# Attention part of a graph kernel: masks made in a group every second key tile, GpSimd's sums behind the group, a shorter chain of row maxima

## The chip, the cores and the metric

The kernel runs on one core of a Trainium2 chip. Its five engines run their own instruction streams and meet at semaphores: TensorE (PE, with its weight loads PEld) multiplies, VectorE (DVE) and ScalarE (ACT) work element by element, GpSimd (POOL) does too, but reads and writes only SBUF, and SyncE (SP) issues DMAs. The metric is the device time of one launch in microseconds (us). Three runs of the kernel before took 3218.46, 3224.15 and 3226.76 us; the median is 3224.15 us.

## The reference, cut to what matters

Four layers on a graph of 4096 nodes with 128 features, each followed by a residual sum and a layer norm. The first three (a two-way message passing MLP, a GRU, a graph convolution) are products of a 4096 x 4096 adjacency matrix with the features; the change does not touch them. The fourth is masked attention with four heads of 32 columns:

```python
q = (x @ Wq + bq).reshape(n, H, C); k = ...; v = ...
attn = jnp.einsum('nhc,mhc->hnm', q, k) / np.float32(np.sqrt(C))
mask = adj == 0.0
neg = jnp.where(mask[None], -jnp.inf, attn)
m = jnp.max(neg, axis=-1, keepdims=True)
e = jnp.where(mask[None], 0.0, jnp.exp(neg - jnp.where(all_inf, 0.0, m)))
denom = jnp.sum(e, axis=-1, keepdims=True)
out = jnp.einsum('hnm,mhc->hnc', e / denom, v)      # denom == 0 becomes 1
x_r = x @ Ws + bs
beta = sigmoid(concat([out, x_r, out - x_r]) @ Wb)
x = layernorm(x + beta * x_r + (1 - beta) * out)
```

So each query row needs its true masked maximum before its exponentials, their sum, and their product with the values.

## The kernel before, in words

The first part (lines 185 to 661) computes the three matrix layers. The second part is the attention, and all of the change lies there. It works on 8 chunks c of 512 query columns, and in a chunk on 32 key tiles t of 128 keys. For each key tile and each of the 4 heads PE adds a mask into a PSUM bank by a matmul with the identity (L1043), adds the scores on top (L1045), and ACT takes the exponential into the SBUF tile `E` (L949). PE then multiplies the exponentials of tile t-1 with the values (`sum_values`, L1054). For the denominators GpSimd first adds the exponentials of two key tiles in place, 2 instructions of 128x1024 (L880), and PE multiplies the sum with ones (`count_pair`, L1065); the count of key tiles 2q and 2q+1 is in PE's stream at key tile 2q+3. `E` has three slots before: two for even key tiles, one for odd ones.

Beside this, as fillers, PE and DVE prepare the next chunk: `side_order` writes out by hand, per key tile, up to 6 side items. A `score` item is one matmul of 128 queries with 512 keys (L1010) into one of 4 PSUM banks, which DVE reads by one instruction that adds the query mask and takes the maximum (`masked`, L1170, with `maxima`). A chunk has 128 of them, 32 for each of 4 query tiles. After each 32 DVE reduces the maxima of the query tile (`row_maxima`, L1204 to L1209) and PE transposes them (item `maximum`, L1015). PE is at most 4 side items ahead of DVE. The items `logit` and `turn` and the functions `divide`, `mix` and `finish_norm` finish the chunk before.

DVE makes two kinds of masks from adjacency rows that SP loads into two buffers each: `mask_t` (L1143), one for two key tiles, at each even key tile; and `mask_q` (L1148), a quarter of a query tile's mask, after each eighth `score` item, wherever that stands. Each engine runs its stream in the order written; PE, ACT and SP loop over the middle chunks, DVE and GpSimd are unrolled. Before chunk 0 the side items for it run alone.

In what follows pair n of a chunk (n from 1 to 16) is the stretch from PE's `sum_values` of key tile 2n-2 to that of key tile 2n. A pair has 8 heads' scores, two `sum_values`, one `count_pair` and about 10 side items.

Of the kernel before, what the change touches and what calls it, by code (L numbers as in the profile page):

```python
# [76 lines left out]
def graph_kernel(nc, x, adj, adj_t, weights, bias_cols, bias_rows, wq_rep, wk_rep, bq_rep, bk_rep,  # L77
                 wv, ws_perm, wb_cols, out):
    ctx = ExitStack()
    with ctx:  # L80
# [586 lines left out]
        E = sb("E", [P, 3, HEADS * CHUNK])  # L667
# [62 lines left out]
        DIVIDE_AT, LOGIT_AT, GATE_AT, MIX_AT, XR_AT, TURN_AT, NORM_AT = 3, 8, 9, 11, 12, 14, 16  # L730
# [58 lines left out]
        with nc.Block() as block:  # L789

            @block.sync
            def _(sp):
# [7 lines left out]
                def load_q(c, t, quarter):  # L800

                    at_least(sp, mask_q_ready, 4 * (QT * c + t) + quarter - 1)
                    row = (QT * c + t) * P
                    rows_ = slice(row, row + P) if isinstance(c, int) else bass.ds(row, P)
# [539 lines left out]
```

## Time and profile before

| What | Value |
|---|---|
| median of three runs | 3224.15 us (3218.46 to 3226.76) |
| span of the profiled execution, first to last instruction | 3220.3 us |
| PE busy in the span | 2998.1 us (93%) |
| DVE busy | 2646.0 us (82%) |
| ACT busy | 1740.7 us (54%) |
| POOL busy | 1488.8 us (46%) |
| mean granted TensorE clock | 0.960 of full |

The profile tells of one execution. What lies around its span is not recorded; the span is 3.9 us below the median of the runs. The attention part goes from about 1690 us to the end; the chunks' loop starts at 1855 us and the last chunk, which prepares no other, at 3068.7 us. Busy shares are averages over parts with different limits, so the attention part is read by stretches of two key tiles.

### The profile page before, as it was taken

What the parts mean: (1) busy time and instruction counts of PE and PEld (TensorE: products, weight loads), DVE (VectorE), ACT (ScalarE), POOL (GpSimd) and SP (SyncE); (2) the same over time, 40 slices, a digit from 0 to 9 for tenths busy, and PEclk for the clock granted to TensorE, in tenths of its full rate; (3) what the DMA queues carried; (4) which work ended last, traced back from release to release, by engine and by line L of the source; (5) the groups of instructions that cost most, each with busy time, mean ns of one, the idle gap of its engine ahead of it and who ended that gap; (6) DMA issues with size and microseconds to landing.
All of it is one profiled execution on the core that took longest, in us unless ns stands there. A gap on an engine that the chain in (4) does not pass through costs nothing. (4 is left out here: it accounts for less than half of the span.)

```text
span 3220.3 us, 41843 instructions
## 1 busy us (share of the span) xinstructions
PE 2998.1 (93%) x13536; PEld 1826.0 (57%) x13536; DVE 2646.0 (82%) x3764; ACT 1740.7 (54%) x1877; POOL 1488.8 (46%) x823
## 2 busy tenths in 40 slices
PE   7999999999999999899997899998989998999997
PEld 6788887878777767678774433333333333333332
DVE  6888887888888867888888989897979797988931
ACT  5666666666666566566653044544444444444454
POOL 4555554455543434355432044454445444444454
PEclk9999999999999999999998599999999999999998
DMA  9999998999988867699971233332323232242211
GB/s 362 354 345 350 340 335 316 339 353 332 341 312 314 288 243 285 213 345 354 331 278 49 95 111 99 100 108 86 111 82 109 86 108 93 79 131 83 82 56 43
DMA packets 134504, 679.71 MB, mean 211 GB/s; under 512 B 13088, under 2 KB 18592, under 8 KB 68768
## 3 DMA queue, kind: packets, MB, share of 16 engines
q1 hardware_dynamic: 132640, 675.33, 58.9%
q8 instruction: 125, 2.05, 0.3%
q10 hardware_dynamic: 1664, 1.72, 0.2%
q14 instruction: 75, 0.61, 0.1%
HBM read 674.90 MB, written 2.10 MB: 210 GB/s over the span
## 5 line engine op out<-in xcount | busy, mean ns | idle before, releaser
L550 DVE TENSOR_TENSOR adj_lo<-raw,adj_hi 128x2048 fp32r<-128x2048 f32 x512 | 1197.9, 2360 | 248.0 <-ACT adj_hi L370 239.4
L370 ACT ACTIVATE adj_hi<-raw 128x2048 fp32r<-128x2048 f32 x512 | 977.8, 1916 | 486.5 <-DMA raw<-adj_t_dram 318.8
L880 POOL TENSOR_TENSOR E<-E 128x1024 f32<-128x1024 f32 x256 | 632.0, 2489 | 802.0 <-PE psum L1054 802.0
L949 ACT ACTIVATE E<-psum 128x512 f32<-128x512 f32 x1024 | 579.9, 596 | 665.0 <-PE psum L1045 651.0
L1170 DVE CUSTOM_DVE_ANT_0 masked<-psum,mask_q 128x512 bf16<-128x512 f32 x1024 | 648.9, 685 | 48.6 <-PE psum L1010 43.5
L450 PE MATMUL psum<-adj_hi,x_hi 128*128 128x512 f32 x2048 | 587.0, 409 | 41.3 <-POOL x_lo L333 20.6
L1045 PE MATMUL psum<-QB,K 98*128 98x512 f32 x1024 | 572.8, 593 | 0.0
L457 PE MATMUL psum<-adj_lo,x_hi 128*128 128x512 f32 x2048 | 555.5, 393 | 15.5 <-DVE adj_lo L550 15.0
L453 PE MATMUL psum<-adj_hi,x_lo 128*128 128x512 f32 x2048 | 558.4, 395 | 4.2 <-issue 4.2
L1010 PE MATMUL psum<-K,QA 96*128 96x512 f32 x1024 | 442.6, 484 | 46.4 <-DVE maxima L1170 34.6
L450 PEld LDWEIGHTS psum<-adj_hi,x_hi 128*128 128x128 f32 x2048 | 385.4, 191 | 151.5 <-issue 39.1
L457 PEld LDWEIGHTS psum<-adj_lo,x_hi 128*128 128x128 f32 x2048 | 385.4, 189 | 109.3 <-DVE adj_lo L550 29.2
L453 PEld LDWEIGHTS psum<-adj_hi,x_lo 128*128 128x128 f32 x2048 | 391.8, 191 | 89.0 <-issue 4.7
L1043 PE MATMUL psum<-mask_t,ident_b 128*128 128x512 bf16 x1024 | 406.1, 397 | 9.9 <-ACT E L949 9.7
L1010 PEld LDWEIGHTS psum<-K,QA 96*128 96x128 f32 x1024 | 200.6, 201 | 357.8 <-DVE maxima L1170 253.0
L331 POOL CAST x_hi<-U 128x256 fp32r<-128x256 f32 x128 | 166.0, 1297 | 362.4 <-PE psum L457 360.9
L1054 PE MATMUL psum<-E,values 128*32 128x512 f32 x2048 | 284.6, 629 | 0.0
L1043 PEld LDWEIGHTS psum<-mask_t,ident_b 128*128 128x128 bf16 x1024 | 100.6, 98 | 314.8 <-issue 174.5
L331 POOL CAST x_hi<-V 128x256 fp32r<-128x256 f32 x96 | 141.2, 1470 | 271.5 <-PE psum L457 271.2
L1143 DVE TENSOR_SCALAR mask_t<-raw_t 128x1024 bf16<-128x1024 f32 x128 | 181.4, 1418 | 103.2 <-PE psum L1045 97.2
L333 POOL TENSOR_TENSOR x_lo<-U,x_hi 128x256 fp32r<-128x256 f32 x128 | 212.6, 1661 | 18.9 <-POOL x_hi L331 0.4
L1045 PEld LDWEIGHTS psum<-QB,K 98*128 98x128 f32 x1024 | 209.8, 205 | 11.5 <-issue 11.0
(141 smaller groups left out, 2019.6 us busy)
## 6 DMA issues: line engine op xcount, KB each, us to landing
raw<-adj_t_dram SPq DMA_DIRECT2D x448, 1024.0 KB, 7.0
raw<-adj_dram SPq DMA_DIRECT2D x64, 1024.0 KB, 7.1
raw_q<-adj_dram SPq DMA_DIRECT2D x128, 512.0 KB, 3.6
raw_t<-adj_t_dram SPq DMA_DIRECT2D x128, 512.0 KB, 4.2
out_dram<-y SPq DMA_DIRECT2D x8, 256.0 KB, 2.5
w_sb<-weights_dram ACTq DMA_DIRECT2D x1, 960.0 KB, 8.9
X<-x_dram SPq DMA_DIRECT2D x1, 256.0 KB, 3.2
rows<-bias_rows_dram ACTq DMA_DIRECT2D x3, 64.0 KB, 11.3
```

Source lines behind the costliest of these rows:

```text
L331: pool.tensor_copy(x_hi[:, slots, :], source[:, n:n + 2, :]).then_inc(stage_hi, 1)
L370: act.activation(adj_hi[:, slot, :], raw[:, slot, :], ACT.Copy, **sums)\
L450: nc.tensor.matmul(accumulator(hs, b), x_hi[:, slot, :], adj_hi[:, slot, b * BANK:(b + 1) * BANK], start=first, stop=False)
L453: nc.tensor.matmul(accumulator(hs, b), x_lo[:, slot, :], adj_hi[:, slot, b * BANK:(b + 1) * BANK], start=False, stop=False)
L457: mm = nc.tensor.matmul(accumulator(hs, b), x_hi[:, slot, :], adj_lo[:, slot, b * BANK:(b + 1) * BANK], start=False, stop=final)
L550: nc.vector.tensor_tensor(adj_lo[:, slot, :], raw[:, slot, :], adj_hi[:, slot, :].bitcast(F32), ALU.subtract)\
L880: pool.tensor_tensor(E[:, q % 2, part_], E[:, q % 2, part_], E[:, 2, part_], ALU.add)\
L949: act.activation(E[:, exp_slot(t), h * CHUNK:(h + 1) * CHUNK], bank(h % 2), ACT.Exp)\
L1010: mm = nc.tensor.matmul(dst, QA[0:96, h, t * P:(t + 1) * P], K[0:96, h, kc * CHUNK:(kc + 1) * CHUNK], start=True, stop=True)
L1043: nc.tensor.matmul(bank(h % 2), ident_b[:, :], mask_t[:, (t // 2) % 2, t % 2, :], start=True, stop=False)
L1045: nc.tensor.matmul(bank(h % 2), K[0:98, h, t * P:(t + 1) * P], QB[0:98, h, :], start=False, stop=True).then_inc(scores_done, 1)
L1170: nc.vector.tensor_tensor_reduce(out=masked[:, j % 4, :], in0=src, in1=mask_q[:, t % 2, kc * CHUNK:(kc + 1) * CHUNK], scale=1.0, scalar=-3e38,
```

## The change

`E` gets a fourth slot, so that even and odd key tiles have two each; ACT's waits for the odd slot move back by one pair. DVE's work at an even key tile is put in one group ahead of the side items: first what finishes the chunk before (`divide`, `mix`, `finish_norm`, whose key tiles change from 3 to 6, 11 and 16 to 4, 5, 6, 8, then 12, then 16), then `mask_t`, then one quarter of `mask_q`, for a query tile that comes later than before. SP loads in the same order. GpSimd's sums of pair q, which before waited for the exponentials and `summed` alone, now also wait until the masks of the group at key tile 2q+2 are made. GpSimd's reciprocal root for the layer norm moves ahead of the sums of its pair. The chain of row maxima loses two of its five steps: the maximum's floor is -1e28, so the step that reset masked-out rows is gone, and the negated maximum is written where it is needed instead of being copied there.

```diff
-        E = sb("E", [P, 3, HEADS * CHUNK])
+        E = sb("E", [P, 4, HEADS * CHUNK])
...
-        DIVIDE_AT, LOGIT_AT, GATE_AT, MIX_AT, XR_AT, TURN_AT, NORM_AT = 3, 8, 9, 11, 12, 14, 16
+        DIVIDE_AT, LOGIT_AT, GATE_AT, MIX_AT, XR_AT, TURN_AT, NORM_AT = (4, 5, 6, 8), 9, 10, 12, 13, 14, 16
...
-            return (t // 2) % 2 if t % 2 == 0 else 2
+            return 2 * (t % 2) + (t // 2) % 2
+
+        def quarter_of(c, i):
+
+            tile = QT * (c + 1) + 1 + i // 4
+            return (tile, i % 4) if not isinstance(c, int) or tile < NT else None
...
-                        for item in order[t]:
-
-                            if item[0] == "score" and item[3] == KC - 1:
-                                if item[1] + 1 < QT:
-                                    load_q(c + 1, item[1] + 1, item[2])
-                                elif more:
-                                    load_q(c + 2, 0, item[2])
+                        if t % 2 == 0 and with_prep and quarter_of(c, t // 2):
+                            load_q(*quarter_of(c, t // 2))
...
+                        if c > 0 and 2 * q == TURN_AT:
+                            rsqrt(pool, LAST_NORMS + 2 + c - 1, QT)
                         for hp in range(2):
                             part_ = slice(2 * hp * CHUNK, 2 * (hp + 1) * CHUNK)

                             pool.wait_ge(exp_done, HEADS * (NT * c + 2 * q + 1) + 2 * hp + 2)
                             pool.wait_ge(summed, NT * c + 2 * q + 1)
-                            pool.tensor_tensor(E[:, q % 2, part_], E[:, q % 2, part_], E[:, 2, part_], ALU.add)\
+
+                            pool.wait_ge(mask_t_ready, min(PAIRS * c + q + 3, PAIRS * NC))
+                            pool.wait_ge(mask_q_ready, min(4 * (QT * (c + 1) + 1) + q + 2, 4 * NT))
+                            pool.tensor_tensor(E[:, q % 2, part_], E[:, q % 2, part_], E[:, 2 + q % 2, part_], ALU.add)\
                                 .then_inc(pair_added, 1)
-                        if c > 0 and 2 * q == TURN_AT:
-                            rsqrt(pool, LAST_NORMS + 2 + c - 1, QT)
...
-                                at_least(act, summed, NT * c + t - 1)
+                                at_least(act, summed, NT * c + t - 3)
                             if t % 2 == 1 and h % 2 == 0:
-                                at_least(act, pair_added, 2 * (PAIRS * c + q - 1) + h // 2 + 1)
+                                at_least(act, pair_added, 2 * (PAIRS * c + q - 2) + h // 2 + 1)
...
-                        if kc == KC - 1 and QT * c + t + 1 < NT:
-
-                            make_mask_q(*divmod(QT * c + t + 1, QT), h)
+                        if kc == KC - 1 and isinstance(c, int) and c == 0:
+
+                            make_mask_q(t + 1, h)
...
                     chain.link(nc.vector.tensor_reduce(row_max[:, :], maxima[:, :, :], AX.X, ALU.max))
-                    chain.link(nc.vector.scalar_tensor_tensor(row_max[:, :], row_max[:, :], -BIG / 10, row_max[:, :],
-                                                              op0=ALU.is_gt, op1=ALU.mult))
-                    chain.link(nc.vector.tensor_scalar(minus_hi[:, :], row_max[:, :], -1.0, None, ALU.mult))
-                    chain.link(nc.vector.tensor_copy(spread[:, :, 96], minus_hi[:, :].bitcast(F32)))
-                    nc.vector.scalar_tensor_tensor(spread[:, :, 97], row_max[:, :], -1.0, minus_hi[:, :].bitcast(F32),
+                    chain.link(nc.vector.tensor_scalar(spread[:, :, 96].bitcast(F32R), row_max[:, :], -1.0, None,
+                                                       ALU.mult))
+                    nc.vector.scalar_tensor_tensor(spread[:, :, 97], row_max[:, :], -1.0, spread[:, :, 96],
                                                    op0=ALU.mult, op1=ALU.subtract).then_inc(spread_ready, 1)
...
-                        if t % 2 == 0 and t + 2 < NT:
-                            make_mask_t(c, t // 2 + 1)
-                        elif t % 2 == 0 and with_prep:
-                            make_mask_t(c + 1, 0)
-                        if with_finish and DIVIDE_AT <= t < DIVIDE_AT + QT:
-                            divide(c - 1, t - DIVIDE_AT)
+
+                        if with_finish and t in DIVIDE_AT:
+                            divide(c - 1, DIVIDE_AT.index(t))
                         if with_finish and t == MIX_AT:
                             mix(c - 1)
...
                         if with_finish and t == NORM_AT:
                             finish_norm(c - 1)
+                        if t % 2 == 0 and t + 2 < NT:
+                            make_mask_t(c, t // 2 + 1)
+                        elif t % 2 == 0 and with_prep:
+                            make_mask_t(c + 1, 0)
+                        if t % 2 == 0 and with_prep and quarter_of(c, t // 2):
+                            make_mask_q(*quarter_of(c, t // 2))
                         j = sides(order[t], c, base, j)
...
-    nc = bacc.Bacc("TRN2", target_bir_lowering=False, num_devices=1)
+    nc = bacc.Bacc("TRN2", target_bir_lowering=False, num_devices=1, dynamic_dma_scratch_size=1024)
```

The last line frees SBUF for the larger `E`. Three places of the instruction streams show what moves. The names are those of the program; a line that says `ISA masked,maxima` is the reading of one `score` item.

GpSimd's stream in a middle chunk, with the semaphores that each instruction waits for, before:

```order
L851 COPY xc<-V 128x512 [waits side_done]
L880 TENSOR_TENSOR E<-E 128x1024 [waits summed,exp_done] x14
L131 TENSOR_TENSOR norm_rstd<-norm_ve,minus_half 128x4 [waits variance_ready]
L880 TENSOR_TENSOR E<-E 128x1024 [waits summed,exp_done] x18
L851 COPY xc<-V 128x512 [waits side_done]
```

and after:

```order
L848 COPY xc<-V 128x512 [waits side_done]
L882 TENSOR_TENSOR E<-E 128x1024 [waits mask_t_ready,mask_q_ready,summed,exp_done] x12
L131 TENSOR_TENSOR norm_rstd<-norm_ve,minus_half 128x4 [waits variance_ready]
L882 TENSOR_TENSOR E<-E 128x1024 [waits mask_t_ready,mask_q_ready,summed,exp_done] x20
L848 COPY xc<-V 128x512 [waits side_done]
```

Each sum has two more semaphores to wait for, and the reciprocal root stands one pair earlier.

VectorE's stream at the end of a chunk (key tiles 29 to 31, then the first items of the next chunk; `minus_hi` and `spread` carry the negated maxima, `xt` is the next chunk's input), before:

```order
L1148 TENSOR_SCALAR mask_q<-raw_q 128x1024
L1204 TENSOR_REDUCE row_max<-maxima 128x4
L1205 SCALAR_TENSOR_TENSOR row_max<-row_max 128x4
L1207 TENSOR_SCALAR minus_hi<-row_max 128x4
L1208 COPY spread<-minus_hi 128x4
L1209 SCALAR_TENSOR_TENSOR spread<-row_max,minus_hi 128x4
L1143 TENSOR_SCALAR mask_t<-raw_t 128x1024
L1181 CAST QA<-psum 2x4x128
L1143 TENSOR_SCALAR mask_t<-raw_t 128x1024
L1157 COPY xt<-psum 128x512
```

and after:

```order
L1204 TENSOR_REDUCE row_max<-maxima 128x4
L1205 TENSOR_SCALAR spread<-row_max 128x4
L1207 SCALAR_TENSOR_TENSOR spread<-row_max,spread 128x4
L1143 TENSOR_SCALAR mask_t<-raw_t 128x1024
L1148 TENSOR_SCALAR mask_q<-raw_q 128x1024
L1181 CAST QA<-psum 2x4x128
L1143 TENSOR_SCALAR mask_t<-raw_t 128x1024
L1148 TENSOR_SCALAR mask_q<-raw_q 128x1024
L1157 COPY xt<-psum 128x512
```

The quarter of `mask_q` ahead of the chain is gone, the chain has three steps, and each `mask_t` has a quarter of `mask_q` behind it.

VectorE's stream where the chunk before is mixed, before (key tile 11, between the items of key tiles 10 and 11):

```order
L1170 ISA maxima 128x1
L1233 TENSOR_TENSOR xr<-xr,att 128x512
L1235 TENSOR_TENSOR xr<-xr,beta 128x512
L1236 TENSOR_TENSOR mixed<-xr,att 128x512
L1256 COPY xr<-xr_next 128x512
L1170 ISA masked,maxima<-psum,mask_q 128x512
```

and after (key tile 12):

```order
L1170 ISA maxima 128x1
L1231 TENSOR_TENSOR xr<-xr,att 128x512
L1233 TENSOR_TENSOR xr<-xr,beta 128x512
L1234 TENSOR_TENSOR mixed<-xr,att 128x512
L1251 COPY xr<-xr_next 128x512
L1143 TENSOR_SCALAR mask_t<-raw_t 128x1024
L1148 TENSOR_SCALAR mask_q<-raw_q 128x1024
L1170 ISA masked,maxima<-psum,mask_q 128x512
```

The four steps now stand in one group with the two masks, and the sums of GpSimd wait for its end.

## Rows read from the trace of the kernel before

**Rows 1.** The page, part 1: busy time of each engine in the span.

```profile
PE 2998.1 (93%) x13536; PEld 1826.0 (57%) x13536; DVE 2646.0 (82%) x3764; ACT 1740.7 (54%) x1877; POOL 1488.8 (46%) x823
```

**Rows 2.** Groups of instructions, attention part: count | busy us, mean ns | idle before.

```profile
L1170 DVE CUSTOM_DVE_ANT_0 masked<-psum,mask_q 128x512 bf16<-128x512 f32 x1024 | 648.9, 685 | 48.6 <-PE psum L1010 43.5
...
L1143 DVE TENSOR_SCALAR mask_t<-raw_t 128x1024 bf16<-128x1024 f32 x128 | 181.4, 1418 | 103.2 <-PE psum L1045 97.2 <-DMA raw_t<-adj_t_dram 5.5 <-issue 0.3
L1148 DVE TENSOR_SCALAR mask_q<-raw_q 128x1024 bf16<-128x1024 f32 x128 | 159.8, 1248 | 2.0 <-DMA raw_q<-adj_dram 2.0
```

**Rows 3.** Single lines, 1855 to 3220 us: ns min/median/max, first and last start.

```profile
L880 POOL TENSOR_TENSOR E<-E x256: 2327/2377/2847, 1869.6 to 3193.8; 128x1024 f32<-128x1024 f32 x128
L1143 DVE TENSOR_SCALAR mask_t<-raw_t x128: 680/1243/2861, 1855.0 to 3175.3; 128x1024 bf16<-128x1024 f32 x128
L1205 DVE SCALAR_TENSOR_TENSOR row_max<-row_max x28: 161/164/2135, 1901.9 to 3056.5; 128x4 f32<-128x4 f32 x28
L1226 DVE RECIPROCAL denom<-denom x32: 939/947/953, 2040.5 to 3202.5; 128x128 f32<-128x128 f32 x32
L1235 DVE TENSOR_TENSOR xr<-xr,beta x8: 691/691/2271, 2082.8 to 3210.2; 128x512 f32<-128x512 f32 x8
L1256 DVE COPY xr<-xr_next x8: 421/2478/2481, 1915.0 to 3114.2; 128x512 f32<-128x512 f32 x8
```

**Rows 4.** Order of time, pair 3 of a chunk: start, length, engine, line, what.

```profile
2402.39 1.07 PE L1054 MATMUL psum<-E,values 128*32 128x512 f32 x8
...
2403.64 4.72 POOL L880 TENSOR_TENSOR E<-E 128x1024 f32<-128x1024 f32 x2 [3.88 <-PE psum L1054]
...
2404.05 1.06 PE L1065 MATMUL psum<-E,ones 128*32 128x512 f32 x8
...
2406.20 2.71 DVE L1143 TENSOR_SCALAR mask_t<-raw_t 128x1024 bf16<-128x1024 f32 x1
```

**Rows 5.** Waits, 1800 to 3150 us: total, times, longest.

```profile
PEld psum L1010 <- DVE maxima L1170: 230.8, 317, 2.1
```

**Rows 6.** Busy time by stretch: length, engines' busy (instructions), PEclk, DMA share, GB/s.

```profile
2402.39:2413.99 11.60, 10.56 (x51) 3.94 (x50) 11.53 (x26) 4.66 (x9) 4.72 (x2) 0.99 0.35 99
2413.99:2426.51 12.52, 12.52 (x54) 4.80 (x53) 10.50 (x31) 4.47 (x8) 4.69 (x2) 0.88 0.47 154
2436.47:2447.82 11.35, 9.93 (x50) 3.76 (x50) 11.21 (x24) 4.55 (x9) 5.09 (x2) 1.00 0.24 84
2447.82:2458.71 10.89, 9.78 (x53) 4.03 (x52) 10.13 (x30) 4.65 (x9) 5.17 (x2) 1.00 0.04 15
2458.71:2470.31 11.60, 9.80 (x50) 3.75 (x49) 11.42 (x30) 4.47 (x8) 6.13 (x3) 1.00 0.12 27
2470.31:2490.59 20.28, 19.78 (x105) 8.19 (x104) 19.91 (x46) 9.12 (x17) 10.32 (x4) 1.00 0.60 205
2490.59:2500.23 9.64, 9.64 (x52) 3.95 (x51) 9.07 (x23) 4.56 (x9) 4.72 (x2) 1.00 0.18 57
2500.23:2530.00 29.77, 29.64 (x154) 12.06 (x153) 29.10 (x70) 13.46 (x25) 14.59 (x6) 1.00 0.35 119
2530.00:2543.09 13.09, 9.10 (x46) 3.37 (x45) 7.74 (x12) 4.48 (x9) 4.89 (x2) 0.87 0.28 93
2543.09:2558.56 15.47, 11.89 (x57) 4.68 (x56) 5.68 (x11) 9.20 (x15) 4.66 (x2) 1.00 0.24 72
3122.26:3129.83 7.57, 7.35 (x45) 2.77 (x44) 3.14 (x14) 4.34 (x9) 4.70 (x2) 1.00 0.00 0
```

**Rows 7.** Order of time at a chunk's end, pair 15, columns as in rows 4.

```profile
2354.85 2.11 DVE L1205 SCALAR_TENSOR_TENSOR row_max<-row_max 128x4 f32<-128x4 f32 x1
...
2356.99 2.27 DVE L1207 TENSOR_SCALAR minus_hi<-row_max 128x4 fp32r<-128x4 f32 x1
...
2359.72 1.09 PE L1015 MATMUL psum<-ident,spread 128*98 128x128 f32 x4 [3.70 <-DVE spread L1209]
```

**Rows 8.** The page, part 6: DMA issues, count, size, us from issue to landing.

```profile
raw_t<-adj_t_dram SPq DMA_DIRECT2D x128, 512.0 KB, 4.2
```

More of the change, by code:

```diff
@@ L727, in graph_kernel @@
         FINISH = 2
-        DIVIDE_AT, LOGIT_AT, GATE_AT, MIX_AT, XR_AT, TURN_AT, NORM_AT = 3, 8, 9, 11, 12, 14, 16
+        DIVIDE_AT, LOGIT_AT, GATE_AT, MIX_AT, XR_AT, TURN_AT, NORM_AT = (4, 5, 6, 8), 9, 10, 12, 13, 14, 16
         def bank(b):
             return psum[:, b * BANK:(b + 1) * BANK]
-        assert TURN_AT % 2 == 0
+        assert TURN_AT % 2 == MIX_AT % 2 == NORM_AT % 2 == DIVIDE_AT[0] % 2 == DIVIDE_AT[-1] % 2 == 0
+        FLOOR = -1e28
         LAST_NORMS = 10
@@ L765, in side_order @@
                 while rest:
-                    busy = {1: 2, DIVIDE_AT: 2, LOGIT_AT: 1, MIX_AT: 2, XR_AT: 1, TURN_AT: 2, NORM_AT: 1}
+                    busy = {1: 2, DIVIDE_AT[0]: 2, LOGIT_AT: 1, MIX_AT: 2, XR_AT: 1, TURN_AT: 2, NORM_AT: 1}
                     count = (4 if t % 2 == 0 else 6) - busy.get(t, 0)
@@ L798, in load_t, with load_q, body @@
                     sp.dma_start(raw_t[:, j % 2, :, :], src).then_inc(raw_t_in[j % 2], 16)
[L800 to L804, printed above, removed]
+                def load_q(tile, quarter):
+                    at_least(sp, mask_q_ready, 4 * tile + quarter - 1)
+                    row = tile * P
+                    rows_ = slice(row, row + P) if isinstance(row, int) else bass.ds(row, P)
                     sp.dma_start(raw_q[:, quarter % 2, :], adj[rows_, quarter * 2 * CHUNK:(quarter + 1) * 2 * CHUNK])\
                         .then_inc(raw_q_in[quarter % 2], 16)
-                def body(c, with_prep, with_finish, more=True):
-                    order = side_order(with_prep, with_finish)
+                def body(c, with_prep, with_finish):
                     for t in range(NT):
@@ L829, in store @@
                     sp.dma_start(out[rows_, :].rearrange("(t p) d -> p t d", p=P), y[:, :, :]).then_inc(y_out, 16)
-                for t in range(QT):
+                for tile in range(QT + 1):
                     for quarter in range(4):
-                        load_q(0, t, quarter)
-                for quarter in range(4):
-                    load_q(1, 0, quarter)
+                        load_q(tile, quarter)
                 load_t(0, 0)
@@ L839, in _ @@
                     body(c, True, True)
-                body(NC - 2, True, True, more=False)
+                body(NC - 2, True, True)
                 body(NC - 1, False, True)
@@ L1144, in make_mask_t, with make_mask_q @@
                                             ALU.is_equal, ALU.mult).then_inc(mask_t_ready, 1)
-                def make_mask_q(c, t, quarter):
-                    dve.wait_ge(raw_q_in[quarter % 2], 16 * (2 * (QT * c + t) + quarter // 2 + 1))
-                    nc.vector.tensor_scalar(mask_q[:, t % 2, quarter * 2 * CHUNK:(quarter + 1) * 2 * CHUNK],
+                def make_mask_q(tile, quarter):
+                    dve.wait_ge(raw_q_in[quarter % 2], 16 * (2 * tile + quarter // 2 + 1))
+                    nc.vector.tensor_scalar(mask_q[:, tile % 2, quarter * 2 * CHUNK:(quarter + 1) * 2 * CHUNK],
                                             raw_q[:, quarter % 2, :], 0.0, -BIG, ALU.is_equal, ALU.mult)\
@@ L1171, in side @@
                             out=masked[:, j % 4, :], in0=src,
-                            in1=mask_q[:, t % 2, kc * CHUNK:(kc + 1) * CHUNK], scale=1.0, scalar=-3e38,
+                            in1=mask_q[:, t % 2, kc * CHUNK:(kc + 1) * CHUNK], scale=1.0, scalar=FLOOR,
                             op0=ALU.add, op1=ALU.max, accum_out=maxima[:, h, kc:kc + 1]).then_inc(side_read, 1)
-                        if kc == KC - 1 and QT * c + t + 1 < NT:
-                            make_mask_q(*divmod(QT * c + t + 1, QT), h)
+                        if kc == KC - 1 and isinstance(c, int) and c == 0:
+                            make_mask_q(t + 1, h)
                         if kc == KC - 1 and h == HEADS - 1:
@@ L1276, in _ @@
                     if c >= NC - 4:
-                        make_mask_q(0, 0, c - (NC - 4))
+                        make_mask_q(0, c - (NC - 4))
                 prep = [item for items in side_order(True, False) for item in items]
```

1 line of the change is left out of this document (removed).

## The prediction

> **What bounds the kernel now.** Read the engines' totals first [rows 1]: PE is busy 93% of the span and DVE 82%, so by totals PE bounds. The change touches only the attention part, so the second view is the groups of instructions there [rows 2]. The reader is to see that a mask of 128x1024 takes 1.42 us (mask_t) or 1.25 us (mask_q) on average, and then, in the view of single lines, that its shortest is 0.68 us and its longest 2.86 us [rows 3]. The same instruction on the same shape has two prices.
>
> The order of time shows why [rows 4]. GpSimd's two sums run from 2403.64 to 2408.36. A mask_t starts at 2406.20, inside them, and lasts 2.71 us, to 2408.91. Its fast price behind the end of the second sum, 2408.36, would be 2409.0. So VectorE stands still until GpSimd is done and only then does its 0.68 us. The reciprocal, 939 to 953 ns in 32 uses [rows 3], never shows it, nor does the reading of a side item, mean 685 [rows 2]; xr<-xr,beta, with two inputs in SBUF, shows it once (2.27 for 0.69), and the copy to xr in most uses (2.48 for 0.42) [rows 3].
>
> The Trainium skill, SBUF — State Buffer, section "Who interferes with whom", states that VectorE shares a pair of SBUF ports with GpSimd: an instruction in a two-port mode, or one with two SBUF inputs while GpSimd reads, fully blocks until the other's instruction ends. By that rule, the trace agrees with 2.71 against 0.68.
>
> What the stall costs the end is in the third view, the waits [rows 5]: PE's loads for side items waited 231 us for DVE's maxima, in 317 pieces. The view of stretches [rows 6] puts it in place. Pair 11 takes 9.64 us with PE busy all through, and I read that as the floor of a pair with 10 side items. Pairs 3, 4, 6, 7 and 8 of the same chunk take 10.9 to 12.5, pair 15, with almost no items, 13.1. A pair of the last chunk, which has no side items, takes 7.57. So PE bounds where DVE keeps up, and the stalls of DVE bound in about seven of sixteen pairs.
>
> **The change part by part.** The masks first. Each chunk has 16 of each kind; at 1.42 and 1.25 instead of 0.68 they lose 16 x (0.74 + 0.57) = 21 us of DVE time. In the group they run while GpSimd waits for them, at 0.68 each. I don't count these 21 us but what PE gets of them, pair by pair against the floor [rows 6]:
>
> - pair 3: 11.60 to 9.64, 2.0
> - pair 4: 12.52 to 10.7, 1.8 (9.64 and about 1.1 for the logit, whose four-pass f32 products I price like a sum over values, 1.07 [rows 4])
> - pair 6: 11.35 to 9.64, 1.7 (the mix and the copy at 2.48)
> - pair 7: 10.89 to 9.8, 1.1
> - pair 8: 11.60 to 9.7, 1.9
> - pairs 9 and 10: 20.28 to 19.5, 0.8
> - pairs 12 to 14: 29.77 to 29.3, 0.5
> - pair 15: 13.09 to 7.6, 5.5
> - pair 16: 15.47 to 15.2, 0.3 (the turn of the chunk stays: the loop's end, the input, the queries)
>
> That is 15.6 us a chunk. Pairs 1, 2, 5 and 11 stand near the floor and give nothing.
>
> Pair 15 deserves its own working. Key tile 30 needs the transposed maxima, and DVE's chain for them meets GpSimd's sums: its second step took 2.11 and its third 2.27 [rows 7], and PE stood 3.70 us. In the stretch the granted clock is then 0.87 instead of 1.00 [rows 6]. After the change the sums of key tiles 28 and 29 wait for the group at key tile 30, which stands behind the chain, so they can't meet it. The sums before them (26 and 27) start behind the group at key tile 28, at about 5.2 us of pair 14 (below), and end at 9.9; the last side item is read at about 9.5, so the chain waits 0.4 at most and is done by 10.5. PE asks for it after a sum, a count and two heads of key tile 30, at about 9.6 + 1.0 + 1.0 + 0.9 = 12.5. Cover 2 us.
>
> **What the new wait costs.** GpSimd's sums of a pair now start behind DVE's group, and PE's count stands in order, with a side item and the next scores queued behind it. Count it in a floor pair [rows 4]: PE's sum at 0, count at 1.66, DVE reaches the group at 3.81 (where mask_t starts now). Two masks at 0.68: 5.2. Two sums at 2.38 [rows 3]: 9.95. The next count is due at 9.64 + 1.66 = 11.3. So the new wait has a cover of 1.35 us, and a plain group costs nothing. Longer groups eat it. Key tile 4: the zero test, priced like xr<-xr,beta, 0.69, and a reciprocal 0.95, make 1.64, 0.3 over. Key tile 8: a row chain of three steps, about 0.6 with its semaphores, a reciprocal, a product of 0.69, 2.2, 0.9 over. Key tile 12: three products of 0.69, the copy at 0.42, 2.5 and some 0.2 of links, 1.4 over. Key tile 16: a row chain and four norms, 1.7, 0.4 over. Sum 3.0 us a chunk; PE pays it at the count of the next pair.
>
> The trace has no sum behind such a wait, so both ends: 2.33 to 2.85 a sum [rows 3]. At the low end the cover grows by 0.1 and the cost falls to 2.6; at the high end it shrinks by 0.95, and the four long groups cost 3.8 more, 6.8. I take the median, 2.38, since the sums no longer meet masks.
>
> The rest has one answer. The loads move with the masks: SP issues them when the buffer's mask of two groups before is made, some 19 us ahead, and they land in 4.2 [rows 8]. The two dropped chain steps save about 0.17 to 0.2 each; beside PE's work that is nothing, and in the preparation of chunk 0, which has four chains and only DVE to set its pace, about 1.6 in all. The fourth slot of E loosens ACT's waits, and none of them ends a wait now.
>
> **Sum.** A middle chunk gains 15.6 - 3.0 = 12.6; six of them 76. Chunk 0 finishes no other, so it has the gains of pairs 9, 10 and 12 to 16, 7.1, and I add 1.5 for its other masks: 8.6. The last chunk gains nothing: its pairs of 7.57 hold no wait for DVE. With 1.6 for the preparation, 86 us. The span of 3220.3 becomes 3220.3 - 86 = 3134. The median of the runs shown is 3.9 above that span; I carry this over: 3138 us, 2.7% less.
>
> **The rivals.**
> (a) The chain stays blocked. Two of its three steps, and the variance step after the turn, stand outside the group, at key tiles where GpSimd may be summing. For it: 2.11 and 2.27 in one chain [rows 7]. Against it: of 28 chains the middle one has 0.164 in that step, longest 2.135 [rows 3]. If half the chains lose two sums, 4.75, and PE's lead of four items hides about half, that is 2 x 2.4 = 4.8 a chunk, over seven 33: 3171. The rule named above speaks for this one: by it both steps (a scalar step in SBUF and one with two SBUF inputs) can still be shut out.
> (b) No long group reaches PE, since DVE gets ahead: the 3.0 come back six times, 18, and PE, without its pause in pair 15, keeps its clock into pair 16: 3116.
> (c) Slower: the new wait becomes the clock. From the group's end two sums (4.75), a count (1.06), a side item and its reading (1.0), two masks (1.36) close a round of 8.2. The floor is 9.64, so a round must be longer by 1.4 before it decides, and by 2.4 in every pair before the gain is gone. If sums take 2.85 each and a round has 2 us more in its masks, it is 11.1: 1.5 x 13 pairs x 7 chunks = 137 on 3138, with the 18 already counted, 3257.
> (d) The grouping doesn't do what it says: a group arrives while the sums of the pair before still run, and the masks stall as before. It would need sums that end after 9.64 + 3.8 = 13.4 instead of 9.95. Then about 3218.
>
> **How the numbers follow.** The forecast has 0.60, (a) 0.18, (b) 0.12, (c) 0.05, (d) 0.05. The predicted time is the forecast's, 3138. The range takes in (b)'s side and (a), from 3108 (3116 less some more clock) to 3185 (3171 and sums of 2.85): what is left out is (c), (d) and tails, under 0.2. About 0.3%, 10 us, is what a measurement here tells from no change. Faster takes in the forecast, (a) and (b), 0.90; the same is (d), 0.05; slower is (c), 0.05.
>
> **What would show it.** Both masks at 0.68 to 0.7 in the mean, GpSimd's sums starting right behind mask_q and not behind PE; the waits of PE for maxima well under 231; pair 15 near 7.6 with the clock at 1.00; waits of PE's count for GpSimd's sums, near zero before, a few us a chunk and only behind key tiles 4, 8, 12 and 16. The forecast is wrong if PE waits at the count in plain pairs (c), if chain steps of over 2 us stay (a), or if pairs with quick masks still take over 10 us, which would mean that the floor was not DVE's to give.

## The result, and the profile after

The changed kernel takes 3127.36 us (median of 4 runs, 3125.45 to 3127.81), the kernel before 3221.31 us beside it (4 runs, 3211.46 to 3226.76). The ratio is 0.9711, 95% interval 0.9696 to 0.9726. Run twice more beside the experiments, the same kernel stood at 0.9730 (0.9713 to 0.9748) and 0.9727 (0.9701 to 0.9753). The forecast was 3138 us.

The page of the changed kernel, part 1, the answer to [rows 1]:

```profile
PE 2957.2 (95%) x13414; PEld 1823.8 (58%) x13536; DVE 2453.2 (78%) x3700; ACT 1738.5 (56%) x1877; POOL 1450.8 (46%) x823
```

DVE is busy 193 us less, although it makes the same masks. The groups of instructions show where that went, the answer to [rows 2], and the single lines from the loop's start on (ns min/median/max), the answer to [rows 3]:

```profile
L1148 DVE TENSOR_SCALAR mask_q<-raw_q 128x1024 bf16<-128x1024 f32 x128 | 91.1, 712 | 0.0
L1143 DVE TENSOR_SCALAR mask_t<-raw_t 128x1024 bf16<-128x1024 f32 x128 | 88.3, 691 | 93.1 <-PE psum L1045 92.2
```

```profile
L1143 DVE TENSOR_SCALAR mask_t<-raw_t x128: 682/690/697, 1847.7 to 3081.8; 128x1024 bf16<-128x1024 f32 x128
L1148 DVE TENSOR_SCALAR mask_q<-raw_q x108: 683/686/691, 1848.9 to 2932.1; 128x1024 bf16<-128x1024 f32 x108
L882 POOL TENSOR_TENSOR E<-E x256: 2335/2376/2827, 1865.1 to 3100.3; 128x1024 f32<-128x1024 f32 x128
```

In the loop no mask is stalled any more: the longest of 236 took 697 ns, where mask_t alone reached 2861 [rows 3]. The two mask groups fell from 341.2 us [rows 2] to 179.4. GpSimd's sums keep their median, and the long ones among them are gone: 76 of 256 took over 2.5 us before, 2 do now.

The stretches of the same chunk, the answer to [rows 6] (length, then busy time of PE, PEld, DVE, ACT and POOL with their instructions, PEclk, DMA share, GB/s): pairs 3, 4, 6, 7, 8, 9 with 10, 11, 12 to 14, 15 and 16.

```profile
2358.45:2369.07 10.62, 9.70 (x51) 3.96 (x51) 9.38 (x26) 4.55 (x9) 5.96 (x4) 1.00 0.41 145
2369.07:2380.37 11.30, 11.30 (x54) 4.45 (x54) 9.78 (x29) 4.58 (x9) 5.17 (x3) 1.00 0.31 102
2390.12:2399.84 9.72, 9.72 (x50) 3.76 (x50) 8.34 (x22) 4.46 (x9) 2.31 (x2) 1.00 0.14 34
2399.84:2410.62 10.78, 9.58 (x52) 4.04 (x53) 8.64 (x32) 4.55 (x9) 7.11 (x4) 1.00 0.18 68
2410.62:2419.91 9.29, 9.29 (x49) 3.76 (x49) 8.86 (x28) 4.56 (x9) 4.19 (x4) 1.00 0.33 93
2419.91:2439.57 19.66, 19.56 (x103) 8.23 (x104) 15.55 (x46) 9.13 (x17) 11.09 (x5) 1.00 0.50 184
2439.57:2449.21 9.64, 9.64 (x51) 3.96 (x51) 8.30 (x21) 4.56 (x9) 4.71 (x3) 1.00 0.33 110
2449.21:2478.55 29.34, 29.23 (x151) 12.10 (x153) 24.87 (x71) 13.48 (x25) 13.94 (x7) 1.00 0.31 108
2478.55:2486.26 7.71, 7.36 (x44) 2.70 (x44) 2.67 (x8) 4.35 (x9) 5.24 (x3) 1.00 0.38 137
2486.26:2503.66 17.40, 13.53 (x55) 5.15 (x55) 6.27 (x12) 9.20 (x15) 4.67 (x2) 0.90 0.22 64
```

Read length against PE's busy time. In pairs 4, 6, 8 and 11 they are equal: PE is the bound. Pairs 3 and 7 hold 0.9 and 1.2 us in which PE does nothing. Pair 11, the floor of [rows 6], is 9.64 as before, while DVE's busy time in it fell from 9.07 to 8.30: a gain for DVE that PE has no use for. Pair 15 shows the largest step, 13.09 to 7.71.

One chunk can mislead, so the experiments are compared by averages over the six middle chunks, each pair taken from the starts of PE's `sum_values` in the order of time. The forecast's column nets its gains against its costs of the new wait; key tile 4's wait falls on pair 3, 8's on pair 5, 12's on pair 7, 16's on pair 9.

| us | before | after | gain | forecast |
|---|---|---|---|---|
| pair 3 | 11.82 | 10.62 | 1.20 | 1.7 |
| pair 4 | 12.07 | 11.29 | 0.78 | 1.8 |
| pair 5 | 9.96 | 9.75 | 0.21 | -0.9 |
| pair 6 | 11.37 | 9.72 | 1.66 | 1.7 |
| pair 7 | 10.89 | 10.78 | 0.11 | -0.3 |
| pair 8 | 11.61 | 9.29 | 2.32 | 1.9 |
| pairs 9, 10 | 20.40 | 19.65 | 0.74 | 0.4 |
| pairs 12 to 14 | 29.66 | 29.34 | 0.32 | 0.5 |
| pair 15 | 13.36 | 7.71 | 5.65 | 5.5 |
| pair 16 | 15.07 | 15.35 | -0.28 | 0.3 |
| whole chunk | 173.95 | 161.30 | 12.65 | 12.6 |
| chunk 0 | 163.62 | 152.67 | 10.95 | 8.6 |

The loop begins with ACT's first copy of the queries, here of the kernel before and then of the changed kernel (start, length):

```profile
1854.98 1.91 ACT L929 ACTIVATE QB<-QA 98x2048 fp32r<-98x2048 f32 x1 [98.47 <-DVE QA L1181]
```

```profile
1847.66 1.91 ACT L929 ACTIVATE QB<-QA 98x2048 fp32r<-98x2048 f32 x1 [97.29 <-DVE QA L1181]
```

From there to the end of the spans, 3220.3 and 3126.0, it is 1365.3 and 1278.3 us, 87.0 less: 6 x 12.65 = 75.9 in the middle chunks, 10.95 in chunk 0, and what is left lies mostly in the last one. Two more profiled executions of the changed kernel have 1277.9 and 1278.8. The other 7.3 us lie before the loop, and 6.2 of them before anything that the change touches: the attention part's first copy (`xt` by ACT) starts at 1696.40 before and at 1690.19 after, and in other executions of code that is the same up to there anywhere from 1687.5 to 1697.4. So the experiments below are compared by the length of the loop beside their medians.

Where the new wait is felt, the order of time in pair 3 of the chunk above shows (start, length; in brackets PE's or GpSimd's idle time and what ended it), the answer to [rows 4]:

```profile
2356.35 4.70 POOL L882 TENSOR_TENSOR E<-E 128x1024 f32<-128x1024 f32 x2 [7.17 <-DVE mask_q L1148]
2358.45 1.06 PE L1054 MATMUL psum<-E,values 128*32 128x512 f32 x8
2361.10 1.06 PE L1065 MATMUL psum<-E,ones 128*32 128x512 f32 x8 [0.92 <-POOL E L882]
...
2363.25 0.95 DVE L1224 RECIPROCAL denom<-denom 128x128 f32<-128x128 f32 x1
2364.24 0.70 DVE L1143 TENSOR_SCALAR mask_t<-raw_t 128x1024 bf16<-128x1024 f32 x1
2364.84 0.69 DVE L1148 TENSOR_SCALAR mask_q<-raw_q 128x1024 bf16<-128x1024 f32 x1
2365.08 1.06 PE L1054 MATMUL psum<-E,values 128*32 128x512 f32 x8
2365.70 4.72 POOL L882 TENSOR_TENSOR E<-E 128x1024 f32<-128x1024 f32 x2 [4.66 <-DVE mask_q L1148]
```

The sums begin 0.17 us behind the end of mask_q, 2365.53, and the masks take their 0.69. But the count starts 2.65 us into the pair, where 1.66 is its place: the group before held a zero test and a reciprocal ahead of the masks, so its sums ended only at 2361.05.

### The profile page after: what moved, and what is told of

The parts are those of the page before. It is cut to its first block and busy times, and to the rows that moved or that the text cites. A ratio compares the mean times of both kernels' runs of the same rounds, so it can differ in the third digit from the quotient of the medians.

```text
span 3126.0 us, 41892 instructions
## 1 busy us (share of the span) xinstructions
PE 2957.2 (95%) x13414; PEld 1823.8 (58%) x13536; DVE 2453.2 (78%) x3700; ACT 1738.5 (56%) x1877; POOL 1450.8 (46%) x823
## 5 line engine op out<-in xcount | busy, mean ns | idle before, releaser
L882 POOL TENSOR_TENSOR E<-E 128x1024 f32<-128x1024 f32 x256 | 603.5, 2377 | 743.0 <-DVE mask_q L1148 628.3
L1170 DVE CUSTOM_DVE_ANT_0 masked<-psum,mask_q 128x512 bf16<-128x512 f32 x1024 | 658.2, 687 | 158.0 <-PE psum L1010 157.3
L1045 PE MATMUL psum<-QB,K 98*128 98x512 f32 x1024 | 561.8, 584 | 2.1 <-ACT E L949 2.1
L1010 PE MATMUL psum<-K,QA 96*128 96x512 f32 x1024 | 427.1, 476 | 16.6 <-DVE QA L1162 7.4
L1043 PE MATMUL psum<-mask_t,ident_b 128*128 128x512 bf16 x902 | 352.4, 391 | 8.8 <-ACT E L949 8.8
L331 POOL CAST x_hi<-U 128x256 fp32r<-128x256 f32 x128 | 185.9, 1452 | 346.8 <-PE psum L457 345.2
L1054 PE MATMUL psum<-E,values 128*32 128x512 f32 x2048 | 275.8, 611 | 0.0
L331 POOL CAST x_hi<-V 128x256 fp32r<-128x256 f32 x96 | 126.2, 1315 | 285.5 <-PE psum L457 285.4
L333 POOL TENSOR_TENSOR x_lo<-U,x_hi 128x256 fp32r<-128x256 f32 x128 | 206.0, 1609 | 18.8 <-POOL x_hi L331 0.4
L333 POOL TENSOR_TENSOR x_lo<-V,x_hi 128x256 fp32r<-128x256 f32 x96 | 162.8, 1696 | 14.2 <-POOL x_hi L331 0.4
```

Source lines behind the costliest of these rows:

```text
L1010: mm = nc.tensor.matmul(dst, QA[0:96, h, t * P:(t + 1) * P], K[0:96, h, kc * CHUNK:(kc + 1) * CHUNK], start=True, stop=True)
L1043: nc.tensor.matmul(bank(h % 2), ident_b[:, :], mask_t[:, (t // 2) % 2, t % 2, :], start=True, stop=False)
L1045: nc.tensor.matmul(bank(h % 2), K[0:98, h, t * P:(t + 1) * P], QB[0:98, h, :], start=False, stop=True).then_inc(scores_done, 1)
L1054: mm = nc.tensor.matmul(bank(OUT_BANK)[h * C:(h + 1) * C, :], values[:, t, h * C:(h + 1) * C], E[:, exp_slot(t), h * CHUNK:(h + 1) * CHUNK ...
L1170: nc.vector.tensor_tensor_reduce(out=masked[:, j % 4, :], in0=src, in1=mask_q[:, t % 2, kc * CHUNK:(kc + 1) * CHUNK], scale=1.0, scalar=FLOOR,
```

## The experiments

**Without GpSimd's wait for the masks.** Everything else stays: the groups, the fourth slot, the three-step chain.

```diff
-                            pool.wait_ge(mask_t_ready, min(PAIRS * c + q + 3, PAIRS * NC))
-                            pool.wait_ge(mask_q_ready, min(4 * (QT * (c + 1) + 1) + q + 2, 4 * NT))
```

> The changed kernel without the two new waits of GpSimd, so its sums start as soon as the exponentials are there; the four slots, the grouped masks and the three-step chain stay. Theory (the ports are held by one engine at a time, and the wait is what keeps the two apart): mask_t, 3.8 us into a pair, falls into the second sum again and its mean goes from 0.69 back to 1.5 us or more, mask_q behind it stays near 0.7; the chain at a chunk's end meets the sums of key tiles 28 and 29 and pair 15 goes from 7.7 back to 12 to 13 us. Seven chunks by 5, and some 15 for other pairs: 3165 to 3195 us. Rival (slots, order and the short chain gave the gain): 3127, within 8.

Measured: 3220.38 us, ratio to the kernel before 1.0011 (0.9994 to 1.0027). The whole gain is gone, more than was expected: pair 15 lost 4.3 us, near the 5 named, but the other pairs of a middle chunk lost about 8 us and not 2, as pairs 2, 4, 6 and 8 grew by 1.3 to 1.8 each. The groups of this kernel, and a plain pair (pair 11) and the chunk's end (pair 15) in order of time:

```profile
L1141 DVE TENSOR_SCALAR mask_t<-raw_t 128x1024 bf16<-128x1024 f32 x128 | 214.1, 1673 | 100.6 <-PE psum L1043 99.6
L1146 DVE TENSOR_SCALAR mask_q<-raw_q 128x1024 bf16<-128x1024 f32 x128 | 108.1, 844 | 0.0
```

```profile
2490.90 4.71 POOL L880 TENSOR_TENSOR E<-E 128x1024 f32<-128x1024 f32 x2 [5.25 <-PE psum L1052]
...
2493.45 2.71 DVE L1141 TENSOR_SCALAR mask_t<-raw_t 128x1024 bf16<-128x1024 f32 x1
...
2496.08 0.68 DVE L1146 TENSOR_SCALAR mask_q<-raw_q 128x1024 bf16<-128x1024 f32 x1
...
2530.73 4.66 POOL L880 TENSOR_TENSOR E<-E 128x1024 f32<-128x1024 f32 x2 [5.03 <-PE psum L1052]
2530.76 2.35 DVE L1203 TENSOR_SCALAR spread<-row_max 128x4 fp32r<-128x4 f32 x1
2533.15 2.26 DVE L1205 SCALAR_TENSOR_TENSOR spread<-row_max,spread 128x4 f32<-128x4 f32 x1
```

The mask_t starts inside the sums and ends 0.55 us behind their end, as in [rows 4]; mask_q behind it is then free. Two steps on four elements a row take 4.6 us between them, and pair 15 is back at 12.02 on average (13.36 before, 7.71 with the wait). So the groups, the fourth slot and the shorter chain together bring nothing without the wait: what pays is that GpSimd waits. None of the three was run alone in the kernel before.

**GpSimd's sums cut down**, in the kernel before and in the changed one.

```diff
+                            thin_ = slice(2 * hp * CHUNK, 2 * hp * CHUNK + 8)
...
-                            pool.tensor_tensor(E[:, q % 2, part_], E[:, q % 2, part_], E[:, 2 + q % 2, part_], ALU.add)\
+                            pool.tensor_tensor(E[:, q % 2, thin_], E[:, q % 2, thin_], E[:, 2 + q % 2, thin_], ALU.add)\
```

> The kernel before, with GpSimd's sums cut to 8 of 1024 columns, so the denominators leave out almost all of the odd key tiles; every wait stays. Theory (GpSimd's hold on the ports is the whole cost): masks at 0.69 wherever they stand, pairs at 9.6 to 9.8 but for the logit's, pair 15 near 7.7: 16 us less in each of six chunks and 10 in chunk 0, 3105 to 3125 us. Rival (DVE has too much to do, the grouping only ordered it better): 3190 or more.

> The changed kernel, with GpSimd's sums cut to 8 of 1024 columns in the same way; every wait stays, so the sums still begin behind the group but end at once. Theory (what is left of the sums' cost is the count's wait behind long groups and the chain shut out at key tile 22, 3.3 us a chunk): 3103 to 3112 us. Rival (the gate costs more than that, in every pair): under 3095.

Measured: 3110.73 us (ratio 0.9674, 0.9654 to 0.9694) and 3107.49 us (0.9661, 0.9639 to 0.9683), both as expected. The groups in the kernel before with thin sums, from 1800 us on:

```profile
L1144 DVE TENSOR_SCALAR mask_t<-raw_t 128x1024 bf16<-128x1024 f32 x128 | 88.2, 690 | 102.7 <-PE psum L1046 96.9 <-DMA raw_t<-adj_t_dram 5.2 <-issue 0.3
...
L881 POOL TENSOR_TENSOR E<-E 128x8 f32<-128x8 f32 x256 | 46.7, 203 | 1276.4 <-PE psum L1055 1275.9 <-issue 0.5
```

With the old order and no wait, the masks take 690 ns, because there is hardly a sum to stand behind. The loop takes 1254.0 us and 1258.4 in one execution each, while the medians differ by 3.2 us the other way: without the sums the grouping is worth nothing that these runs can tell. The sums could also have cost time by coming late for whoever waits for them. The waits of the kernel before rule that out: the only ones on the sums, from 1800 us on, are those of one count (total, times, longest).

```profile
PEld psum L1065 <- POOL E L880: 4.1, 1, 4.1
PE psum L1065 <- POOL E L880: 3.2, 1, 3.2
```

So what the change gains is what GpSimd cost VectorE, and what followed from that. Of the 111 us that the sums cost the loop before (1365.3 - 1254.0), the changed kernel keeps 20 (1278.3 - 1258.4).

**The fourth slot of E taken away**, with the wait kept.

```diff
-        E = sb("E", [P, 4, HEADS * CHUNK])
+        E = sb("E", [P, 3, HEADS * CHUNK])
...
-                                at_least(act, summed, NT * c + t - 3)
+                                at_least(act, summed, NT * c + t - 1)
...
-                                at_least(act, pair_added, 2 * (PAIRS * c + q - 2) + h // 2 + 1)
+                                at_least(act, pair_added, 2 * (PAIRS * c + q - 1) + h // 2 + 1)
```

> The changed kernel with three slots of E as before, and ACT's waits for the odd slot as before; GpSimd's waits for the masks stay. Theory (the later sums need the fourth slot): the exponentials of heads 2 and 3 of an odd key tile are due about 9 us into a pair and wait for the second sum, which ends at 10, and PE waits behind them: 0.5 to 1.2 us in 13 pairs of 7 chunks, 3170 to 3235 us. Rival (the slot is not needed): 3127, within 8.

Measured: 3164.62 us, ratio 0.9840 (0.9822 to 0.9857), somewhat better than the range named for it and far from the rival's 3127. ACT's waits from 1800 us on, here and then in the changed kernel (total, times, longest):

```profile
ACT E L949 <- POOL E L882: 280.6, 180, 4.1
```

```profile
ACT E L949 <- POOL E L882: 46.7, 34, 1.4
```

Held-back sums free the odd slot late, and ACT, which was never the bound, then holds up the scores: pair 2 grows to 11.37 (9.09), pair 6 to 12.36 (9.72). The loop takes 35.5 us more. The slot is what makes the wait affordable; some 40% of the gain hangs on it.

**mask_q back behind each eighth item**, SyncE's loads of it as before, and GpSimd's sums waiting for mask_t alone.

```diff
...
-                            pool.wait_ge(mask_q_ready, min(4 * (QT * (c + 1) + 1) + q + 2, 4 * NT))
...
-                        if kc == KC - 1 and isinstance(c, int) and c == 0:
+                        if kc == KC - 1 and QT * c + t + 1 < NT:
...
-                        if t % 2 == 0 and with_prep and quarter_of(c, t // 2):
-                            make_mask_q(*quarter_of(c, t // 2))
```

> The changed kernel with the quarters of mask_q back behind each eighth side item, and SyncE's loads of them as before; GpSimd waits for mask_t alone. Theory (a mask outside the group meets the sums again): mask_q's mean from 0.71 back above 1.1 us, mask_t stays near 0.7, and since the group is 0.6 us shorter the counts wait less; the two nearly cancel in plain pairs, long pairs lose: 3135 to 3165 us. Rival (mask_t and the chunk's end are all that mattered): 3127 or less.

Measured: 3132.77 us, ratio 0.9729 (0.9709 to 0.9748): just under the range expected (3135 to 3165) and above the rival's 3127, so neither is borne out by the time alone. Its single line, ns min/median/max:

```profile
L1152 DVE TENSOR_SCALAR mask_q<-raw_q x108: 687/691/2574, 1872.4 to 2941.9; 128x1024 bf16<-128x1024 f32 x108
```

In the loop 34 of 108 take over 1 us, up to 2.57, and the mean is 1.05, near the 1.1 expected; the median is not touched, so once the sums start late, two thirds of the places at an eighth item lie outside them. Those 34 cost VectorE some 39 us, yet the loop is only 2.8 us longer than the changed kernel's. The group's second half is nearly free to leave out.

**The chain of five steps** in the changed kernel, with the floor that goes with it.

```diff
...
-                    chain.link(nc.vector.tensor_scalar(spread[:, :, 96].bitcast(F32R), row_max[:, :], -1.0, None,
-                                                       ALU.mult))
...
+                    chain.link(nc.vector.scalar_tensor_tensor(row_max[:, :], row_max[:, :], -BIG / 10, row_max[:, :],
+                                                              op0=ALU.is_gt, op1=ALU.mult))
+                    chain.link(nc.vector.tensor_scalar(minus_hi[:, :], row_max[:, :], -1.0, None, ALU.mult))
+                    chain.link(nc.vector.tensor_copy(spread[:, :, 96], minus_hi[:, :].bitcast(F32)))
...
```

> The changed kernel with the old chain of five steps for the row maxima; all else as changed. Theory (the chain's length hardly counts, where it stands against GpSimd's sums does): two steps of 0.2 us by four chains in the preparation, 1.6 us, and at most 1 us a chunk where the chain is blocked: 3129 to 3136 us. Rival (the shorter chain carries a good part of the gain): 3145 or more.

Measured: 3140.70 us, ratio 0.9763 (0.9747 to 0.9780), between the two theories. The loop takes 7.0 us more than in the changed kernel: pairs 4, 9 and 12 of the middle chunks 0.39, 0.38 and 0.46 on average, each of them the pair of a chain or the one behind it. A chain that meets no sum takes 0.40 us more with five steps (1.00 for 0.60), so PE gets nearly all of it there. The preparation of chunk 0 took 161.3 us from the first copy to the loop, but executions with three steps had 157.5 to 160.2 and the kernel before, with five, 158.6 (158.4 with thin sums), so there it can't be told. Which of DVE's later instructions hands the delay on to PE was not followed up. Beside the wait the shorter chain is worth some 7 of the 87 us; in the kernel before with thin sums the five steps delay none of these pairs (11.14, 9.84 and 9.83).

**The long groups shortened, items dealt anew.** The reciprocals move behind the masks or into odd key tiles, the parts of `mix` to key tiles 10, 12, 14, the norms to 18; the side items are dealt anew to match.

```diff
+                        if with_finish and t == 4:
+                            no_zeros(c - 1)
+                        if with_finish and t in (5, 7):
+                            invert((t - 3) // 2 * 2 - 1)
...
+                        if with_finish and t == 10:
+                            differ(c - 1)
...
+        ITEMS = {1: 4, 2: 4, 3: 6, 4: 2, 5: 6, 6: 4, 7: 6, 8: 4, 9: 5, 10: 4, 11: 6, 12: 2, 13: 6, 14: 2, 15: 5,
```

> A version that shortens DVE's groups ahead of the masks: reciprocals stand behind the masks or at odd key tiles, the first step of the mix goes to key tile 10, the copy to 14, the norms to 18, and the side items are dealt so that the row chains end right ahead of a group (key tiles 7, 15, 21, 27). Theory (what is left of the new wait is the long groups at key tiles 4, 12 and 16 and the chain shut out at 22, together 1.0 + 1.3 + 0.4 + 0.6 us a chunk): pairs 3, 9 and 12 fall to about 9.7, pair 7 by 0.6 to 1.3, in all 2.6 us in each of six chunks: 3108 to 3116 us, some 14 us under the changed kernel of the same chip. Rival (PE's own work bounds those pairs, the waits at the count only take the place of others): within 4 us of the changed kernel.

> The changed kernel once more, to be compared with the others of this chip: every theory expects 3122 to 3132 us.

Measured: 3126.78 us (ratio 0.9723, 0.9707 to 0.9739) and, for the changed kernel on the same chip, 3131.10 (0.9730). The expected 3108 to 3116 was missed. The waits did go, pair 3 to 9.65 and pair 9 to 9.64; but pairs 8, 10, 11 and 13, now with one item more, went from 9.29 and 9.64 to 10.05, 9.89, 9.87 and 9.89. The loop gained 5.3 us. Two things were changed at once, and the second ate most of the first.

**The long groups shortened, nothing else.** The same moves within VectorE's stream, with the items, and so PE's stream, as the changed kernel has them; the norms go from key tile 16 to 18.

```diff
-        DIVIDE_AT, LOGIT_AT, GATE_AT, MIX_AT, XR_AT, TURN_AT, NORM_AT = (4, 5, 6, 8), 9, 10, 12, 13, 14, 16
+        DIVIDE_AT, LOGIT_AT, GATE_AT, MIX_AT, XR_AT, TURN_AT, NORM_AT = (4, 5, 6, 8), 9, 10, 12, 13, 14, 18
...
+                        if with_finish and t in (5, 7):
+                            invert(t - 4)
...
+                        if with_finish and t in (4, 6):
+                            invert(t - 4)
```

> The changed kernel with its side items dealt exactly as they are, and only DVE's groups shortened: reciprocals behind the masks at key tiles 4 and 6 and at the head of 5 and 7, the mix's first step at key tile 10, the norms at 18. The study of short groups took the waits away but dealt the items anew, and pairs with more items grew. Theory (the long groups are what is left of the new wait): pair 3 from 10.6 to 9.7, pair 7 from 10.8 to 10.1, pair 9 from 10.0 to 9.7, the others as they are, 2 us in each of six chunks: 10 to 14 us under the changed kernel of the same chip, about 3117. Rival (the wait at a count only shifts the same work to a later pair): within 4 us of it.

> The changed kernel once more, beside the trimmed one on the same chip: every theory expects 3122 to 3134 us.

Measured: 3120.42 us (3110.15 to 3125.18; ratio 0.9688, 0.9661 to 0.9715) beside 3130.61 (3125.38 to 3134.21) for the changed kernel. The two intervals of the ratios overlap, so the medians alone would not settle it; the traces do. A chunk takes 159.24 us instead of 161.32, the loop 1266.6 (it begins at 1856.8) instead of 1278.8. Pairs 3 and 7, to be read against the stretches above:

```profile
2363.76:2373.40 9.64, 9.64 (x50) 3.96 (x50) 9.36 (x25) 4.55 (x9) 5.98 (x3) 1.00 0.36 133
2404.01:2414.06 10.05, 9.57 (x53) 4.05 (x53) 8.18 (x32) 4.55 (x9) 6.38 (x3) 1.00 0.41 148
```

Pair 3 stands at the floor, pair 7 has 0.5 us of its 1.2 left, and pair 9 loses its wait (10.01 to 9.84). So 12.2 us of what the sums still cost is the length of VectorE's groups, as forecast, and this version is the fastest complete one here.

## Why the prediction was right, and where it was not

**The stalls and who causes them: right.** Masks at 0.69 in the loop (the mean of mask_q, 712 ns, holds two of 2.3 us in the preparation, which the change leaves unguarded), sums right behind mask_q, and the two experiments that take away the wait or the sums leave no other cause: before, nothing but one count waited for a sum.

**The gain per pair: right as a sum, not in each term.** 12.65 a chunk for 12.6 is partly luck. Pair 4 gave 0.78 instead of 1.8, and not by the mechanism forecast. [rows 6] has PE busy through all of its 12.52 us, at a granted clock of 0.88, so no stall of DVE was there to take away. The same pair in another chunk of that execution, at a clock of 1.00:

```profile
2061.55:2072.67 11.12, 11.12 (x55) 4.52 (x54) 10.60 (x29) 4.47 (x8) 4.69 (x2) 1.00 0.51 162
```

That is as long as in the kernel before with thin sums (11.14), and shorter than after the change (11.29). The other five middle chunks had 0.88 to 0.92 in pair 4 and took 11.99 to 12.52; after the change all six have 1.00. So the change gave this pair its clock back, and nothing else. Why the clock fell there before, no run shows. The logit costs 11.29 - 9.64 = 1.65, not the 1.1 priced from a sum over values. Pair 8 gave 2.32 for 1.9, since its floor is 9.29 and not 9.7. Pairs 9 and 10 gave 0.74 for 0.4; some 0.26 of that is one chunk whose pair 9 had a clock of 0.85 before. Where a pair without stall stands in the same view, its length beats a floor put together from parts.

**Pair 15: right.** 5.65 for 5.5, the clock at 1.00 in it in all seven chunks that have one. Before, PE waited for the chain, and the granted clock in pair 15 was 0.76 to 0.87.

**The price of the new wait: near in size, wrong in place.** Forecast 0.3, 0.9, 1.4 and 0.4 behind key tiles 4, 8, 12 and 16, 3.0 in all; measured 0.98, 0, 1.28 and 0.18, 2.4 in all, against the same pairs with thin sums (9.64, 9.75, 9.50 and 9.83). The working took every pair to be 9.64 long. Pair 2 is 9.09, so the count behind key tile 4's group is due 0.55 earlier. Pair 4, with the logit in it, is 11.29, so the longer group of key tile 8 has cover to spare. That the wait behind key tile 16 stayed so small, though pair 8 is only 9.29, was not followed up. The due time of the count, not only the length of the group, has to be taken from the pair it stands in.

**The chain, rival (a): nearly absent, but there.** The forecast had the chain free of the sums everywhere. Of 28 chains in the loop 21 are. The one at key tile 22 is not, in any of the seven chunks that have one (pair 11 of the chunk above):

```profile
2444.84 4.71 POOL L882 TENSOR_TENSOR E<-E 128x1024 f32<-128x1024 f32 x2 [4.93 <-DVE mask_q L1148]
...
2446.53 0.19 DVE L1204 TENSOR_REDUCE row_max<-maxima 128x4 f32<-128x32 f32 x1
2446.75 0.48 DVE L1205 TENSOR_SCALAR spread<-row_max 128x4 fp32r<-128x4 f32 x1
...
2447.27 2.30 DVE L1207 SCALAR_TENSOR_TENSOR spread<-row_max,spread 128x4 f32<-128x4 f32 x1
```

The step at 2446.75 ends with the first sum (2444.84 + 2.38 = 2447.22), the next one waits for the second, to 2449.55. Pair 12 is 0.62 us over the floor (10.26), 0.4 of it by the sums, since 9.85 is left with thin ones. That is the mechanism of rival (a) at a tenth of its 33 us. The Trainium skill, SBUF — State Buffer, section "Who interferes with whom", which spoke for that rival, also says that a reduction on this chip never takes part in the contention. The trace agrees: the reduction at 2446.53, inside the first sum, took its 0.19.

**The chain's two dropped steps: wrong.** In the chunks they were put at nothing beside PE's work. With them back, the loop takes 7.0 us more: in pairs 4, 9 and 12 of the middle chunks PE's work doesn't cover them, and PE stands idle for 0.3 to 0.6 us.

**Chunk 0: too low.** 10.95 for 8.6. Pair 15 gave 6.9 there instead of 5.5 (14.47 to 7.56, its clock 0.76 before), and pairs 3 to 8, for which I had added 1.5, gave 2.8.

**The rest.** The preparation was forecast to gain 1.6; it took 158.6 before and 157.5 after, within what it varies by in the same code, so this can't be told. The last chunk was forecast to give nothing and gave about half a microsecond. Pair 16 was forecast to gain 0.3 and lost 0.28. The turn into the last chunk aside, it takes 15.5 to 15.8 us where its granted clock is 1.00 and 16.9 to 17.4 where it is 0.90, before and after; three of the middle chunks had the low one before, four after. So of rival (b) neither half came: the clock was not kept into pair 16, and the long groups did reach PE. Rivals (c) and (d) fall by the stretches at 9.64 and by the masks at 0.69.

**The total.** 86 was forecast, 84 of it in the loop; the loop gave 87.0. The medians of the three comparisons differ by 94, 86 and 88 us. The nearness is in part luck: in a middle chunk the microsecond missing in pair 4 is made good by the wait that did not come in pair 5.

**Two signs were wrong.** PE's waits for the maxima were to fall well under 231 us [rows 5]. In the changed kernel they are:

```profile
PEld psum L1010 <- DVE maxima L1170: 211.4, 289, 1.5
PEld psum L1065 <- POOL E L882: 29.0, 31, 4.1
```

They hardly fell, and with thin sums, in the fastest loop, they are 213.5. In pair 11, with PE busy from end to end, loads for side items still wait 0.84 us for DVE, in the shadow of a matmul. The total was the wrong view for the cost; what it costs the end is read from the length of the pair against PE's busy time. The other sign, pairs with quick masks that still take over 10 us, came in pairs 3, 4, 7 and 12 (10.62, 11.29, 10.78 and 10.26), but doesn't mean what it was to mean: with thin sums 3, 7 and 12 take 9.64, 9.50 and 9.85, so GpSimd's sums still hold them, through the count and one chain, and pair 4 is PE's own work.

## What to carry to other kernels

Where one VectorE instruction on one shape has two durations, look for a GpSimd instruction that ends just before the long one does; if so, let GpSimd start behind the VectorE work it shuts out, and give its operands a further buffer, as the wait moves their release. Then keep what stands ahead of that point in VectorE's stream short, because what exceeds the cover there goes to whoever needs GpSimd's result: instructions that GpSimd doesn't shut out, a reciprocal here, belong behind it. Price such a wait with the due time of the pair in which it falls due, and read its cost from stretches, not from a total of waits.

## What the runs showed of the hardware

An instruction on 4 elements a row, 0.17 us by itself, is shut out as fully as a mask of 128x1024: 2.35 and 2.26 us in one chain above. Between two sums issued back to back, one step got through and the next was shut out again, in both chains shown, so each sum can cost a chain one step, however short. GpSimd pays far less in return: in the kernel before, where masks and sums met, 76 of 256 sums took over 2.5 us, none over 2.85 [rows 3], beside a median of 2.38.
